# A feature network on one core: tile 0 in two transfers, eight tile pairs in seven products instead of seven, two pairs' low parts made by transfers instead of one

## The chip, the cores and the metric

One core of a Trainium2 chip runs the whole kernel. The metric is the device time of one execution in microseconds (us), as the median of several runs. Engines are named as in the profile: PE is TensorE's matrix unit, DVE is VectorE, ACT is ScalarE, POOL is GpSimd and SP is SyncE, which here only issues transfers.

## The reference

White and black features (512 x 5120 each) go through the same weights `W_ft` (256 x 5120), are clipped to 0..1, joined, and go through three small layers. Nearly all the work is the first line below, two products of 512 x 5120 by 5120 x 256.

```python
wh = jnp.clip(white_features @ W_ft.T, 0.0, 1.0)
bh = jnp.clip(black_features @ W_ft.T, 0.0, 1.0)
x = jnp.concatenate([wh, bh], axis=1)
x = jax.nn.relu(x @ W1.T + b1)
x = jax.nn.relu(x @ W2.T + b2)
return (x @ W3.T + b3) * side_to_move[:, None]
```

## The kernel before

The inner dimension of 5120 is cut into 40 tiles of 128. A tile is 128 partitions of 1280 numbers: 256 columns of weights, 512 of white features, 512 of black (640 KB). Tiles live in a ring of eight slots (`raw`, `high`, `low`), and SP loads tile t into slot t mod 8 when the low parts of tile t-8 are made.

A single precision product is made from three products of rounded parts: ACT rounds a tile (`split_high`, line 260, into `high`), DVE makes the rest, raw minus high (`split_low`, line 303, or line 373 for two tiles at once, into `low`), and PE adds high x high, high x low and low x high into four banks `acc`. A tile is 12 matmuls of 512 columns (line 427), a pair of tiles 24.

The string `PAIRS` says how each of the 20 pairs is worked:

- `C`: DVE makes both low parts in one instruction (line 373), PE does 24 matmuls.
- `S`: the pair is a 2 x 2 block product in seven products instead of eight, so 21 matmuls (lines 469 to 471). For it DVE makes sums and differences of raw blocks (lines 314, 320, 328, in `make_sums`), ACT rounds them (line 284, in `split_sums`), and DVE makes their low parts (line 363) besides those of the tiles themselves.
- `D`: DVE makes only the low parts of the weights (line 368). For the features ACT writes minus the rounded value into `low` (line 273), and a transfer that POOL issues (line 251) adds the raw features from memory on top. PE does 24 matmuls and waits for the transfer (`raw_added`).

Every engine works its list in program order. If an `S` is followed by a `D`, ACT does the `D` pair's roundings and negations before it rounds the `S` pair's sums. ACT writes a slot only after PE has used what it held (`tile_used`). POOL issues the transfers of `D` pairs first and then the loads of the small parameters (line 255).

The first eight tiles come in finer steps. Tile 0 is loaded in four transfers (weights, two halves of white, black), tiles 1 and 2 in two each, the others whole (lines 214 to 219). Tiles 0 to 3 are also rounded, subtracted and multiplied by pieces (`PIECES`, `tile_in_pieces`), each piece counted in `high_ready` and `low_ready`. The last pair (19) is multiplied bank by bank (`grouped`, line 523), with the clip and the small layers interleaved behind it.

Of the kernel before, what the change touches and what calls it, by code (L numbers as in the profile page):

```python
# [16 lines left out]
BATCH = 512  # L17
IN = 5120
H = 256
# [4 lines left out]
ROW = H + SIDES * BATCH  # L24
# [10 lines left out]

PAIRS = "CCCCSCCSDSSCCCSSCSCC"
SEVENS = [p for p, kind in enumerate(PAIRS) if kind == "S"]
LAST = KT // 2 - 1  # L40
SUM_BUFS = 2
# [6 lines left out]
BLACK = slice(H + BATCH, ROW)  # L48
# [7 lines left out]
FINE = 4  # L56
PIECES = [[W_COLS, slice(H, H + BATCH // 2), slice(H + BATCH // 2, H + BATCH), BLACK]] \
    + [[W_COLS, WHITE, BLACK]] * (FINE - 1) + [[WHOLE]] * (RING - FINE)

ARRIVALS = [PIECES[0]] + [[slice(0, H + BATCH), BLACK]] * 2  # L60
COMES_IN = [[0, 1, 2, 3], [0, 0, 1], [0, 0, 1]]

PARAMS_AFTER = 2 * RING
EXTRA = sum(len(p) for p in PIECES) - RING
# [16 lines left out]
def split_through(t):  # L81

    if t < RING:
        return sum(len(p) for p in PIECES[:t + 1])
    return t + 1 + EXTRA


def columns(t):

    return SINGLES if PAIRS[t // 2] == "S" and t % 2 == 0 else WHOLE  # L90


def transferred(t):
    return PAIRS[t // 2] == "D"

# [6 lines left out]
def feature_net_kernel(  # L102
# [22 lines left out]
    with ctx:  # L125
        def sb(name, shape, dt=f32):
            return ctx.enter_context(nc.sbuf_tensor(name, shape, dt))
# [4 lines left out]
        def sem(name):  # L132
            return ctx.enter_context(nc.semaphore(name))

        raw_flat = sb("raw", [P, RING * ROW])
        raw = raw_flat[:, :].rearrange("p (s n) -> p s n", s=RING)
        high = sb("high", [P, RING, ROW], f32r)
# [31 lines left out]

        piece_loaded = [[sem(f"piece_loaded{t}_{i}") for i in range(len(a))] for t, a in enumerate(ARRIVALS)]  # L170
        raw_loaded = [sem(f"raw_loaded{s}") for s in range(RING)]
        high_ready = sem("high_ready")
        low_ready = sem("low_ready")
        tile_used = sem("tile_used")
        negated = sem("negated")
# [22 lines left out]
        def loaded(t):  # L198

            turn, s = divmod(t, RING)  # L200
            return (turn if s < len(ARRIVALS) else turn + 1) * 16

# [10 lines left out]
        @block.sync  # L213
        def _(sync):
            for s, arrivals in enumerate(ARRIVALS):
                for i, cols in enumerate(arrivals):
                    sync.dma_start(raw[:, s, cols], packed_v[:, s, cols]).then_inc(piece_loaded[s][i], 16)  # L217
            for s in range(len(ARRIVALS), RING):
                sync.dma_start(raw[:, s, :], packed_v[:, s, :]).then_inc(raw_loaded[s], 16)
            for t in range(RING, KT):  # L220

                sync.wait_ge(low_ready, split_through(t - RING))
                if transferred(t - RING):

                    sync.wait_ge(negated, transfers_through(t - RING))
                sync.dma_start(raw[:, t % RING, :], packed_v[:, t, :]).then_inc(raw_loaded[t % RING], 16)

            sync.wait_ge(row_done, 1)
            sync.dma_start(out, out_sb[:, :]).then_inc(out_stored, 16)
            sync.wait_ge(out_stored, 16)  # L230
# [26 lines left out]
        @block.scalar  # L257
        def _(act):
            def split_high(s, cols):
                nc.scalar.activation(high[:, s, cols], raw[:, s, cols], ACT.Copy).then_inc(high_ready, 1)  # L260

            for s in range(RING):
                for i, cols in enumerate(PIECES[s]):
                    act.wait_ge(piece_loaded[s][COMES_IN[s][i]] if s < len(ARRIVALS) else raw_loaded[s], 16)
                    split_high(s, cols)
            def split_pair(p):
                for t in (2 * p, 2 * p + 1):
                    s = t % RING
                    act.wait_ge(raw_loaded[s], loaded(t))

                    act.wait_ge(tile_used, t - RING + 1)
                    if transferred(t):
                        nc.scalar.activation(low[:, s, BOTH], raw[:, s, BOTH], ACT.Copy,  # L273
                                             scale=-1.0).then_inc(negated, 1)
                    split_high(s, columns(t))

            def split_sums(k):
                b = k % SUM_BUFS
                if k >= SUM_BUFS:

                    act.wait_ge(tile_used, 2 * SEVENS[k - SUM_BUFS] + 2)
                for cols, made in zip(SUM_PARTS, PART_MADE):
                    act.wait_ge(sum_made, k * SUM_STEPS + made)
                    nc.scalar.activation(sums_high[:, b, cols], sums[:, b, cols],  # L284
                                         ACT.Copy).then_inc(sums_high_ready, 1)

            for p in range(RING // 2, KT // 2):

                if PAIRS[p] != "D" or PAIRS[p - 1] != "S":
                    split_pair(p)  # L290
                if PAIRS[p] == "S":
                    if PAIRS[p + 1] == "D":
                        split_pair(p + 1)
                    split_sums(SEVENS.index(p))


            act.wait_ge(tile_used, 2 * SEVENS[-1] + 1)
            nc.scalar.activation(shared[:, 1, :], p1[:, :], ACT.Copy).then_inc(p1_copied, 1)

        @block.vector  # L300
        def _(dve):
# [39 lines left out]

            nc.vector.memset(zeros[:, :], 0.0).then_inc(zeros_ready, 1)

            pieces_done = 0
            for s in range(RING):
                for cols in PIECES[s]:
                    pieces_done += 1
                    dve.wait_ge(high_ready, pieces_done)
                    split_low(s, cols)
            for p in range(RING // 2, KT // 2):  # L350
                u, v = 2 * p, 2 * p + 1
                su = u % RING
                if PAIRS[p] == "S":
                    k = SEVENS.index(p)
                    b = k % SUM_BUFS
                    make_sums(k)
                    for t in (u, v):
                        dve.wait_ge(high_ready, split_through(t))
                        split_low(t % RING, columns(t))
                    for i, cols in enumerate(SUM_PARTS):  # L360

                        dve.wait_ge(sums_high_ready, k * len(SUM_PARTS) + i + 1)
                        nc.vector.tensor_tensor(sums_low[:, b, cols], sums[:, b, cols],  # L363
                                                sums_high[:, b, cols].bitcast(f32),
                                                ALU.subtract).then_inc(sums_low_ready, 1)
                elif PAIRS[p] == "D":
                    dve.wait_ge(high_ready, split_through(v))
                    nc.vector.tensor_tensor(low[:, su:su + 2, W_COLS], raw[:, su:su + 2, W_COLS],
                                            high[:, su:su + 2, W_COLS].bitcast(f32),
                                            ALU.subtract).then_inc(low_ready, 2)  # L370
                else:
                    dve.wait_ge(high_ready, split_through(v))
                    nc.vector.tensor_tensor(low[:, su:su + 2, :], raw[:, su:su + 2, :],  # L373
                                            high[:, su:su + 2, :].bitcast(f32), ALU.subtract).then_inc(low_ready, 2)

# [41 lines left out]
        def _(pe):  # L417
# [23 lines left out]
            def tile_in_pieces(s):  # L441

                before = split_through(s) - len(PIECES[s])
                features = PIECES[s][1:]
                for i, at in enumerate(features):
                    side, c = divmod(at.start - H, BATCH)
                    cols = slice(c, c + at.stop - at.start)

                    pe.wait_ge(high_ready, before + i + 2)
                    for hb in range(HB):  # L450
                        product(s, side, hb, high, high, cols)
                    if i == 0:

                        pe.wait_ge(low_ready, before + 1)
                    for hb in range(HB):
                        product(s, side, hb, low, high, cols)
                for i, at in enumerate(features):
                    side, c = divmod(at.start - H, BATCH)
                    cols = slice(c, c + at.stop - at.start)

                    pe.wait_ge(low_ready, before + i + 2)
                    for hb in range(HB):
                        last = product(s, side, hb, high, low, cols)
                last.then_inc(tile_used, 1)
# [40 lines left out]
            for s in range(FINE):  # L505
                tile_in_pieces(s)
# [89 lines left out]
```

## Time and profile before

| | us |
|---|---|
| three runs | 118.11 median (117.73 to 118.37) |
| the profiled execution | 118.48 |
| its span, first to last instruction | 116.7 |
| PE, DVE, ACT busy in that span | 112.5, 101.0, 66.7 |

The profiled execution lies 0.37 us above the median of the runs and inside their spread plus 0.11; 1.8 us of it lie outside the span. Busy time of PE counts matmuls whose ends overlap, so PE's real pace is read from the starts of matmuls that follow each other. TensorE's granted clock is 1.0 of full speed (2.4 GHz) over the whole span.

### The profile page before, as it was taken

The page shows a single profiled execution, that of the slowest core. Times are in us where ns is not written, and L with a number is a line of the kernel's source. Part 1 is how long each engine was busy: PE and PEld are TensorE (multiplying, and loading weights), DVE is VectorE, ACT ScalarE, POOL GpSimd, SP SyncE. Part 2 cuts the span into 40 slices and gives each one's busy share as a digit, 9 for nine tenths or more (in the row PEclk, how much of TensorE's full clock was granted, in tenths as well). Part 3 has the DMA queues.
Part 4 walks back from the last instruction along what each step waited for, and adds up shares of the span by engine and source line. Part 5 has one row for each costly group of instructions (what it writes and reads, how often), then busy time and mean ns, then how long its engine had stood idle before and what let it go on. Part 6 is the DMA issues. An engine that isn't in the chain of part 4 may idle for free.

```text
span 116.7 us, 1385 instructions
## 1 busy us (share of the span) xinstructions
PE 112.5 (96%) x518; PEld 89.4 (77%) x518; DVE 101.0 (87%) x115; ACT 66.7 (57%) x67; POOL 10.7 (9%) x25
## 2 busy tenths in 40 slices
PE   5999999999999999999999999999999999999983
PEld 2586878888878888888888888888888888888650
DVE  0483879899999999999999999999999999936841
ACT  4555777689999923925999309539905991000000
POOL 1000000000015000299600000000000000000000
PEclk9999999999999999999999999999999999999999
DMA  3999999999959999999682999972830000000000
GB/s 91 279 311 396 425 425 414 421 409 412 405 139 383 272 283 311 421 423 391 178 327 54 332 423 414 358 250 32 290 128 0 0 0 0 0 0 0 6 0 1
DMA packets 7294, 27.44 MB, mean 235 GB/s; under 512 B 1248, under 2 KB 1640, under 8 KB 7288
## 3 DMA queue, kind: packets, MB, share of 16 engines
q1 hardware_dynamic: 6488, 26.22, 59.6%
q0 software_dynamic: 800, 1.14, 5.0%
q8 instruction: 4, 0.07, 0.2%
q14 instruction: 2, 0.02, 0.0%
HBM read 27.35 MB, written 0.00 MB: 234 GB/s over the span
## 4 chain that ended last, share of the span: by engine, by line
PE 81%; DMA 6%; DVE 4%; ACT 3%; issue 2%; SPq 2%; DVEq 0%; ACTq 0%
PE acc L427 50%; DMA raw<-packed 6%; PE p L471 5%; PE p L469 5%; PE p L470 5%; PE acc L471 4%; PE acc L469 3%; PE acc L523 3%; PE acc L470 3%; ACT high L260 3%; DVE low L373 2%; SPq L217 2%; PE p L523 2%; PE p L533 1%; PE p L558 0%
## 5 line engine op out<-in xcount | busy, mean ns | idle before, releaser
L260 ACT ACTIVATE high<-raw 128x1280 fp32r<-128x1280 f32 (+3 forms) x49 | 46.0, 989 | 7.5 <-DMA raw<-packed 7.3
L303 DVE TENSOR_TENSOR low<-raw,high 128x1280 fp32r<-128x1280 f32 (+3 forms) x31 | 28.6, 950 | 7.2 <-ACT high L260 6.5
L427 PE MATMUL acc<-high 128*128 128x512 f32 (+1 forms) x98 | 30.7, 394 | 0.6 <-ACT high L260 0.4
L284 ACT ACTIVATE sums_high<-sums 128x1280 fp32r<-128x1280 f32 x14 | 17.9, 1276 | 21.4 <-DVE sums L328 19.7
L427 PE MATMUL acc<-high,low 128*128 128x512 f32 (+1 forms) x98 | 29.8, 385 | 0.0
L427 PE MATMUL acc<-low,high 128*128 128x512 f32 (+1 forms) x98 | 29.0, 385 | 0.0
L427 PEld LDWEIGHTS acc<-high 128*128 128x128 f32 x98 | 18.2, 189 | 6.0 <-ACT high L260 1.8
L373 DVE TENSOR_TENSOR low<-raw,high 128x2560 fp32r<-128x2560 f32 x8 | 22.2, 2816 | 0.0
L427 PEld LDWEIGHTS acc<-high,low 128*128 128x128 f32 x98 | 18.3, 188 | 3.7
L427 PEld LDWEIGHTS acc<-low,high 128*128 128x128 f32 x98 | 18.1, 188 | 3.7
L363 DVE TENSOR_TENSOR sums_low<-sums,sums_high 128x1280 fp32r<-128x1280 f32 x14 | 20.2, 1483 | 0.0
L320 DVE TENSOR_TENSOR sums<-raw 128x1024 f32<-128x1024 f32 x7 | 8.5, 1219 | 0.4 <-DMA raw<-packed 0.4
L469 PE MATMUL p<-sums_high 128*128 128x512 f32 x21 | 8.2, 389 | 0.0
L470 PE MATMUL p<-sums_low,sums_high 128*128 128x512 f32 x21 | 8.2, 389 | 0.0
L471 PE MATMUL p<-sums_high,sums_low 128*128 128x512 f32 x21 | 8.2, 389 | 0.0
L314 DVE TENSOR_TENSOR sums<-sums,raw 128x512 f32<-128x512 f32 (+1 forms) x14 | 6.2, 483 | 0.0
L314 DVE TENSOR_TENSOR sums<-raw,sums 128x512 f32<-128x512 f32 (+1 forms) x14 | 6.2, 483 | 0.0
L251 POOL DMA_DIRECT2D low<-packed x2 | 1.9, 970 | 34.3 <-ACT low L273 34.3
L471 PEld LDWEIGHTS p<-sums_high,sums_low 128*128 128x128 f32 x21 | 3.9, 188 | 0.8
L470 PEld LDWEIGHTS p<-sums_low,sums_high 128*128 128x128 f32 x21 | 3.9, 188 | 0.8
L469 PEld LDWEIGHTS p<-sums_high 128*128 128x128 f32 x21 | 3.9, 188 | 0.8
L328 DVE TENSOR_TENSOR sums<-raw 128x256 f32<-128x256 f32 x7 | 2.9, 417 | 0.0
(77 smaller groups left out, 97.5 us busy)
## 6 DMA issues: line engine op xcount, KB each, us to landing
raw<-packed SPq DMA_DIRECT2D x37, 640.0 KB, 8.4
low<-packed POOLq DMA_DIRECT2D x2, 512.0 KB, 10.1
raw<-packed SPq DMA_DIRECT2D x3, 256.0 KB, 4.3
raw<-packed SPq DMA_DIRECT2D x2, 384.0 KB, 5.2
raw<-packed SPq DMA_DIRECT2D x3, 128.0 KB, 2.2
w_sb<-w1t POOLq DMA_DIRECT2D x1, 64.0 KB, 5.6
w_diag<-w2t POOLq DMA_DIRECT2D x4, 4.0 KB, 4.0
w_diag<-w3t POOLq DMA_DIRECT2D x4, 0.1 KB, 3.9
```

Of the source, the lines that this page charges most:

```text
L260: nc.scalar.activation(high[:, s, cols], raw[:, s, cols], ACT.Copy).then_inc(high_ready, 1)
L284: nc.scalar.activation(sums_high[:, b, cols], sums[:, b, cols], ACT.Copy).then_inc(sums_high_ready, 1)
L303: nc.vector.tensor_tensor(low[:, s, cols], raw[:, s, cols], high[:, s, cols].bitcast(f32), ALU.subtract).then_inc(low_ready, 1)
L314: nc.vector.tensor_tensor(dst, in0, in1, op).then_inc(sum_made, 1)
L320: nc.vector.tensor_tensor(t13, raw[:, u:u + 2, BLACK], raw[:, u, BOTH].rearrange("p (i n) -> p i n", i=2), ALU.subtract).then_inc(sum_made, 1)
L363: nc.vector.tensor_tensor(sums_low[:, b, cols], sums[:, b, cols], sums_high[:, b, cols].bitcast(f32), ALU.subtract).then_inc(sums_low_read ...
L373: nc.vector.tensor_tensor(low[:, su:su + 2, :], raw[:, su:su + 2, :], high[:, su:su + 2, :].bitcast(f32), ALU.subtract).then_inc(low_ready, 2)
L427: return nc.tensor.matmul(acc[side * HB + hb][:, cols], w[:, s, hb * P:(hb + 1) * P], x[:, s, start + cols.start:start + cols.stop], start ...
L469: nc.tensor.matmul(to[:, :], w_high, x_high, start=first, stop=False)
L470: nc.tensor.matmul(to[:, :], w_high, x_low, start=False, stop=False)
L471: return nc.tensor.matmul(to[:, :], w_low, x_high, start=False, stop=stop)
L523: last = nc.tensor.matmul(to[:, cols], w[:, s, hb * P:(hb + 1) * P], x[:, s, x_cols], start=first, stop=(w is low and s == RING - 1))
```

## The change

`PAIRS` changes in six places: pair 8 from `D` to `S`, 9 from `S` to `D`, 11 from `C` to `S`, 12 from `C` to `D`, 15 from `S` to `C`, 16 from `C` to `S`. From pair 4 on there are then eight `S`, six `C` and two `D`, where there were seven, eight and one. Tile 0 comes in two transfers (weights with half of white, the rest), tiles 1 to 7 whole. The weights of tiles 0 to 3 are rounded by DVE with a copy instead of by ACT, and DVE waits for its own copy before it subtracts; PE waits for the new semaphore `weights_rounded` besides `high_ready`.

```diff
-PAIRS = "CCCCSCCSDSSCCCSSCSCC"
+PAIRS = "CCCCSCCSSDSSDCSCSSCC"
-ARRIVALS = [PIECES[0]] + [[slice(0, H + BATCH), BLACK]] * 2
-COMES_IN = [[0, 1, 2, 3], [0, 0, 1], [0, 0, 1]]
+ARRIVALS = [[slice(0, H + BATCH // 2), slice(H + BATCH // 2, ROW)]]
+COMES_IN = [[0, 0, 1, 1]]
+def rounded_through(t):
+
+    return split_through(t) - min(t + 1, FINE)
...
+        weights_rounded = sem("weights_rounded")
...
                 for i, cols in enumerate(PIECES[s]):
+                    if s < FINE and i == 0:
+                        continue
                     act.wait_ge(piece_loaded[s][COMES_IN[s][i]] if s < len(ARRIVALS) else raw_loaded[s], 16)
...
-                for cols in PIECES[s]:
-                    pieces_done += 1
-                    dve.wait_ge(high_ready, pieces_done)
+                for i, cols in enumerate(PIECES[s]):
+                    if s < FINE and i == 0:
+                        dve.wait_ge(piece_loaded[s][0] if s < len(ARRIVALS) else raw_loaded[s], 16)
+                        nc.vector.tensor_copy(high[:, s, cols], raw[:, s, cols]).then_inc(weights_rounded, 1)
+                        dve.wait_ge(weights_rounded, s + 1)
+                    else:
+                        dve.wait_ge(high_ready, rounded_through(s) - len(PIECES[s]) + i + 1)
                     split_low(s, cols)
...
+                pe.wait_ge(weights_rounded, s + 1)
...
-                    pe.wait_ge(high_ready, before + i + 2)
+                    pe.wait_ge(high_ready, rounded + i + 1)
```

The other waits on `high_ready` count with `rounded_through` instead of `split_through`, because ACT now counts four pieces fewer.

## Rows read from the trace of the kernel before

**Rows 1.** The page, busy time by engine.
```profile
PE 112.5 (96%) x518; PEld 89.4 (77%) x518; DVE 101.0 (87%) x115; ACT 66.7 (57%) x67; POOL 10.7 (9%) x25
```
**Rows 2.** Timeline of PE: start us, us, line, tiles, count, idle before.
```profile
3.85 0.76 PE L427 MATMUL acc<-high 128*128 128x256 f32 x2
...
32.29 0.39 PE L471 MATMUL acc<-high,sums_low 128*128 128x512 f32 x1
32.73 0.73 PE L427 MATMUL acc<-high 128*128 128x512 f32 x2
33.29 0.62 PE L427 MATMUL acc<-low,high 128*128 128x512 f32 x2
...
99.50 0.62 PE L427 MATMUL acc<-high 128*128 128x512 f32 x2
...
104.94 0.39 PE L523 MATMUL acc<-high 128*128 128x512 f32 x1
```
**Rows 3.** Timeline of DVE, the same columns: pairs 4 to 9, and line 389.
```profile
21.83 1.23 DVE L320 TENSOR_TENSOR sums<-raw 128x1024 f32<-128x1024 f32 x1 [0.43 <-DMA raw<-packed]
...
29.86 5.55 DVE L373 TENSOR_TENSOR low<-raw,high 128x2560 fp32r<-128x2560 f32 x2
35.33 1.22 DVE L320 TENSOR_TENSOR sums<-raw 128x1024 f32<-128x1024 f32 x1
...
40.54 2.89 DVE L363 TENSOR_TENSOR sums_low<-sums,sums_high 128x1280 fp32r<-128x1280 f32 x2
43.35 0.69 DVE L368 TENSOR_TENSOR low<-raw,high 128x512 fp32r<-128x512 f32 x1
43.95 1.22 DVE L320 TENSOR_TENSOR sums<-raw 128x1024 f32<-128x1024 f32 x1
...
105.14 0.69 DVE L389 TENSOR_TENSOR shared<-acc,shared 128x512 f32<-128x512 f32 x1 [2.07 <-PE acc L427]
```
**Rows 4.** Timeline of ACT at the arrival of tile 2.
```profile
10.02 1.46 ACT L260 ACTIVATE high<-raw 128x256 fp32r<-128x256 f32 x3 [1.95 <-DMA raw<-packed]
```
**Rows 5.** Stretches: length, busy time by engine, granted clock, DMA share, GB/s.
```profile
1.90:6.50 4.60, 4.22 (x16) 2.39 (x15) 1.83 (x4) 2.00 (x5) 0.00 (x0) 1.00 0.94 281
6.50:8.50 2.00, 2.00 (x12) 1.70 (x11) 1.55 (x4) 1.54 (x3) 0.00 (x0) 1.00 0.86 288
...
10.00:20.00 10.00, 9.84 (x42) 7.53 (x41) 8.01 (x10) 8.03 (x10) 0.00 (x0) 1.00 1.02 419
...
63.50:66.00 2.50, 2.50 (x13) 2.07 (x12) 2.50 (x2) 1.71 (x2) 0.00 (x0) 1.00 0.86 227
```
**Rows 6.** SP's queue by stretch (0:10.0, 62.7:70.5, 62.7:71.7): packets, MB, share.
```profile
q1 hardware_dynamic: 1251, 2.48, 76.2%
...
q1 hardware_dynamic: 530, 2.47, 86.2%
...
q1 hardware_dynamic: 646, 2.98, 88.7%
```
**Rows 7.** Line 226, its two issues at 65.6 and 65.9 (tiles 32, 33).
```profile
L226 SPq DMA_DIRECT2D raw<-packed x2: 328/380/432, 65.6 to 65.9; - x2
...
DMA to landing us min/median/max: 4.6/5.2/5.8
```
**Rows 8.** Timeline of ACT around pairs 7 and 8.
```profile
32.98 1.06 ACT L273 ACTIVATE low<-raw 128x1024 fp32r<-128x1024 f32 x1 [0.23 <-DMA raw<-packed]
...
37.22 2.58 ACT L284 ACTIVATE sums_high<-sums 128x1280 fp32r<-128x1280 f32 x2
39.70 1.89 ACT L260 ACTIVATE high<-raw 128x640 fp32r<-128x640 f32 x2
```
**Rows 9.** Line 251, POOL's two transfers, issue to landing.
```profile
DMA to landing us min/median/max: 8.9/10.1/11.3
```
**Rows 10.** Groups by form: busy us, mean ns, idle before and its releasers.
```profile
L399 DVE TENSOR_SCALAR clipped<-clipped 128x256 f32<-128x256 f32 x2 | 0.6, 296 | 0.2
...
L303 DVE TENSOR_TENSOR low<-raw,high 128x256 fp32r<-128x256 f32 x6 | 2.6, 425 | 5.5 <-ACT high L260 5.4
```

More of the change, by code:

```diff
@@ L342, in _ @@
             nc.vector.memset(zeros[:, :], 0.0).then_inc(zeros_ready, 1)
-            pieces_done = 0
             for s in range(RING):
-                for cols in PIECES[s]:
-                    pieces_done += 1
-                    dve.wait_ge(high_ready, pieces_done)
+                for i, cols in enumerate(PIECES[s]):
[5 more added lines that the diff above has]
+                        dve.wait_ge(high_ready, rounded_through(s) - len(PIECES[s]) + i + 1)
                     split_low(s, cols)
@@ L357, in _ @@
                     for t in (u, v):
-                        dve.wait_ge(high_ready, split_through(t))
+                        dve.wait_ge(high_ready, rounded_through(t))
                         split_low(t % RING, columns(t))
@@ L366, in _ @@
                 elif PAIRS[p] == "D":
-                    dve.wait_ge(high_ready, split_through(v))
+                    dve.wait_ge(high_ready, rounded_through(v))
                     nc.vector.tensor_tensor(low[:, su:su + 2, W_COLS], raw[:, su:su + 2, W_COLS],
@@ L371, in _ @@
                 else:
-                    dve.wait_ge(high_ready, split_through(v))
+                    dve.wait_ge(high_ready, rounded_through(v))
                     nc.vector.tensor_tensor(low[:, su:su + 2, :], raw[:, su:su + 2, :],
@@ L444, in tile_in_pieces @@
                 features = PIECES[s][1:]
+                rounded = rounded_through(s) - len(features)
+                pe.wait_ge(weights_rounded, s + 1)
                 for i, at in enumerate(features):
```

## The prediction

> **What bounds the kernel now.** I read the page's busy times first: PE fills 96% of the span and DVE 87% [rows 1], so either may set the end, and shares don't say which. The chain of waits runs through PE nearly everywhere; its one detour behind the start ends at PE's wait for DVE at 32.73 [rows 2]. So I read the two timelines side by side.
>
> PE's pace comes from starts: 24 products of a plain pair take 104.94 - 99.50 = 5.44, or 0.227 each [rows 2]. A pair in seven products has 21 of them, 4.76. From its first product at 3.85 to the last pair at 104.94 PE works twelve plain pairs and seven in seven products, 435 x 0.227 = 98.6 in 101.1 us [rows 2]: 2.5 us are waits. From 32.73 to 104.94 lie 318 products, 72.1 of 72.2 us, so all these waits lie before 32.73.
>
> DVE's pace, start to start: an `S` pair costs 43.35 - 35.33 = 8.02, a `D` pair 43.95 - 43.35 = 0.60, a `C` pair (35.33 - 29.86) / 2 = 2.74 [rows 3]. From 21.83 on, where it waits for tile 9 to land, no instruction of DVE shows idle time ahead of it until line 389, which waits 2.07 us for PE. So there are two full lists side by side: PE's, and DVE's, which starts when tile 9 lands. PE is behind DVE, so PE sets the end, and the reader is to see how small that lead is: DVE needs more time than PE for an `S` (8.02 against 4.76) and wins it back in `C` and `D` (2.74 and 0.60 against 5.44).
>
> **The pairs on PE.** One `S` more saves 3 x 0.227 = 0.68. Of the 2.5 us of waits (0 to 2.5 are the bounds) I take 1.0 as removable, and the rest as tile 0's, whose last columns come no earlier. If only PE counted, the last pair would begin near 103.3 instead of 104.94.
>
> **The pairs on DVE.** From its start s (21.83 before) to the end of pair 18, DVE's list was 7 x 8.02 + 7 x 2.74 + 0.60 = 75.9. It becomes 8 x 8.02 + 5 x 2.74 + 2 x 0.60 = 79.06, so 3.1 longer. What PE can do then follows from two places.
>
> First pair 11, now `S`. The pairs ahead of it on DVE are four `S` (4, 7, 8, 10), two `C` (5, 6) and `D` 9: 4 x 8.02 + 2 x 2.74 + 0.60 = 38.16, so it runs from s + 38.16 to s + 46.18. PE needs the first half of its sums' low parts; that instruction starts at 40.54 - 35.33 = 5.21 after the pair's start and takes half of 2.89, about 1.5 [rows 3], so it is there at s + 38.16 + 6.75 = s + 44.9. Behind it stand 15 products (3.40), the last nine also waiting for the second half at s + 46.3, which is just when they are reached; pair 11 ends on PE at s + 48.4. Pairs 12 to 17 are three plain and three in seven: 3 x 5.44 + 3 x 4.76 = 30.6, so pair 18 could start at s + 79.0.
>
> Second, pair 18 itself: its low parts end 0.08 behind the next start on DVE (2.82 long, 2.74 apart) and PE starts 0.05 later, as at 32.73 against 29.86 + 2.74 [rows 2, 3]. That is s + 79.06 + 0.13 = s + 79.2. Both places say the same: PE has lost its lag and waits for DVE. A restart costs 0.1 (33.29 - 32.73 = 0.56, for two products that take 0.45) [rows 2]. With 5.44 for pair 18, the last pair starts at s + 84.7.
>
> At the old s this is 106.5, against 104.94: **1.6 us slower**. Every microsecond by which tile 9 lands earlier comes off that; call it g. The tail behind is the same, and DVE still has time for its sums ahead of line 389: pair 19's low parts end 2.9 ahead of PE's last pair (s + 81.8 against s + 84.7) where it was 4.4 (s + 78.7 against s + 83.1), so of the 2.07 idle there 0.5 is left [rows 3]. PE's own list would decide again only at g near 3 (106.5 - 103.3).
>
> **The start: how large is g.** Tiles 3 to 9 land one behind the other at the pace of the transfers, 419 GB/s, 1.57 us a tile [rows 5], so g is what the first tiles win. SP issues four transfers fewer, but issue is not the limit: a transfer spends 4.6 to 5.8 us from issue to landing even in a quiet stretch, against 0.33 to 0.43 of issue [rows 7]. Two things count.
>
> (a) Bytes moved. Before, 2.48 MB had moved at 10.0 [rows 6], 8.1 us after the first bytes at 1.9 (the stretches are cut at first bytes); in 1.9 to 6.5 and 6.5 to 8.5 the engines are about 0.9 busy but move only 281 and 288 GB/s, with rows of 1 to 3 KB [rows 5]. The same bytes in whole tiles from an idle queue took 7.0 us (first byte 63.5, 2.47 MB at 70.5) [rows 6]. That is 1.1 less. Tile 0 keeps rows of 2 and 3 KB: its 0.66 MB at 281 instead of 419 GB/s would take back 0.7. But the stream of whole tiles also begins slowly, at 227 GB/s for 2.5 us [rows 5], so tile 0 can lose little against it. Bounds 0.4 and 1.1; I take 0.9, near the upper row.
>
> (b) Bytes moved but not yet landed. At 10.02 the first part of tile 2 is there [rows 4], so 1.70 MB have landed of 2.48: 0.78 MB in unfinished transfers. In the stream of whole tiles, tile 33 lands at 65.9 + 5.8 = 71.7 [rows 7]; 2.62 MB have landed of 2.98: 0.36 MB [rows 6]. If the new start keeps that, another 0.42 MB / 419 GB/s = 1.0 us is won; if the deep queue brings the backlog again, nothing. [rows 4] and [rows 7] show one each; between them I take the middle, 0.5.
>
> So g lies between 0.4 and 2.1 by these rows, and I take 1.4: 1.6 - 1.4 = **0.2 slower**.
>
> A rule of the Trainium skill speaks against (a). "DMA: Bandwidth & Descriptors", Why small descriptors are slow, gives a fixed cost of about 3 cycles a packet on 32-byte beats: estimated from that page, a 1 KB row loses 9% and a 5 KB row 2%, which over the first three tiles is about 0.1 us. By it the sum without (b) would be 1.5 slower. The rows disagree, 281 to 288 GB/s against 419, but they cannot by themselves separate row length from the start of a stream, since whole tiles also ran at 227 GB/s for their first 2.5 us [rows 5].
>
> **The rest, hidden.** DVE's four copies of weights are not in this trace: between the one-input L399 of that width, 0.296, and the subtraction, 0.425 [rows 10]; I take 0.30, as it has one input. Ahead of these subtractions DVE waits 5.4 us for ACT [rows 10], which covers 4 x 0.30; without the cover tile 3's would add 0.3 to PE's start of tile 4, where PE has slack against DVE. ACT gives up four roundings and then isn't asked earlier. PE's first product waits for 256 KB instead of two times 128; tile 0's end hangs on its second transfer, which ends with the same last byte as before. A loss up to 1 us there is hidden, because PE then waits less for DVE at pair 11.
>
> Pair 9's transfers: ACT rounds pair 7's sums when DVE has made them, 3.1 into the pair, until 39.6 and tiles 16 and 17 until 41.4 (2.5 and 1.8 long [rows 8]), then needs 4.24 for two negations and two roundings (37.22 - 32.98) [rows 8]. POOL issues near 43.1 and 45.0; with 8.9 and 11.3 to landing [rows 9] they are there at 52.0 and 56.3, less g. PE reaches tile 18 near 53.3 (32.73 + 4 x 2.72 + 2 x 4.76 and the restart) and tile 19 near 56.0, less about 0.5. So they are in time at g = 1.4, and 1.3 us of lateness would vanish in the wait at pair 11. ACT is free for pair 8's sums at 45.6 and rounds them by 48.1; DVE wants the first at 48.6. Pair 12 repeats this with a quieter queue. All this costs nothing; if the cover goes, each us late beyond it costs one.
>
> **Rivals.** *DVE's longer list outruns its head start.* One mechanism, at pairs 11 and 18: slower by over 0.5% when g is under 1.0. With the backlog back and g = 0.8 the time is 0.8 more, 118.9; if row length buys nothing (a start costs what it costs) and g = 0.3, 1.3 more, 119.4. For it: the backlog of 0.78 MB and the slow start at 63.5; against: 288 GB/s still 5 to 7 us behind the first byte, where rows of 5 KB had 419. Chance 0.33, of which 0.1 for row length. That last case is the one that the Trainium skill's rule, named above, would give.
>
> *The head start is larger.* With g = 2.2, both parts at their upper ends, it is 0.6 less, 117.5. For it: the rows of the quiet stream; against: the queue is deeper here than at 62.7. Chance 0.17. *PE alone decides* (the edit gives all it says, 1.6 less, 116.5) wants g near 3; no row shows that. Chance 0.03.
>
> *Late transfers* at pairs 9 or 12 beyond the cover: by the landing times above, no; if one took 14 us instead of 11.3, about 1 us more. A few per cent, inside the slower chance.
>
> **How the numbers follow.** In this profiled execution (118.48) the sum gives 118.7; its excess over the median, 0.37, is taken as scatter, so against the median 118.11 the forecast is 118.3. About 0.5%, 0.59 us, is what a measurement can tell from no change. Same (g between 1.0 and 2.2) has 0.47, slower 0.33, faster 0.17 + 0.03 = 0.20. The range runs from 117.4 (g = 2.3, just past the rows' upper end) to 119.3 (g = 0.4, the lower end).
>
> **What would show it.** In the profile after: DVE's first L320 earlier than 21.83, by g, and no gap behind it until pair 19; `S` at 8.02; PE waiting for DVE within pair 11 (1 us or so in all) and before pair 18; no wait of PE on a transfer; GB/s in the first 8 us above 281. I am wrong if DVE shows gaps behind ACT's sums at pairs 8 or 11, if PE waits at pairs 9 or 12 for `raw_added`, or if tile 9 lands outside 19.5 to 21.0.

## The result, and the profile after

The changed kernel takes 118.92 us (median of 20 runs, 117.90 to 119.91) against 118.05 (20 runs, 117.59 to 118.53): a ratio of 1.0062, with a 95% interval from 1.0042 to 1.0083. The profiled execution takes 118.94, its span 117.2, and the granted clock is 1.0. The forecast was 118.3, so the time lies inside the range and 0.6 above the forecast: 0.2 slower was said, 0.87 was measured. In all ratios the executions more than 1.5% above their kernel's fastest are left out (two of experiment 2 at 121.1 and 121.5, the one of 122.75 in experiment 5, which is the one profiled there, and the one of 119.91 of the changed kernel).

The page after, busy time by engine and the chain that ended last, and under them the chain of the kernel before:

```profile
PE 112.0 (96%) x515; PEld 88.7 (76%) x515; DVE 104.8 (89%) x128; ACT 68.7 (59%) x67; POOL 12.4 (11%) x27
PE 41%; DVE 29%; DMA 19%; issue 4%; SPq 4%; ACT 1%; DVEq 0%
...
PE 81%; DMA 6%; DVE 4%; ACT 3%; issue 2%; SPq 2%; DVEq 0%; ACTq 0%
```

PE is as full as before [rows 1], and reading only this line one would call it the bound again. The chain says otherwise: 29% of it is DVE's, where it was 4%. DVE's timeline after (start us, us, line, tiles, count, idle before) answers to [rows 3]:

```profile
20.61 1.23 DVE L328 TENSOR_TENSOR sums<-raw 128x1024 f32<-128x1024 f32 x1 [0.45 <-DMA raw<-packed]
...
28.64 5.55 DVE L384 TENSOR_TENSOR low<-raw,high 128x2560 fp32r<-128x2560 f32 x2
34.11 1.22 DVE L328 TENSOR_TENSOR sums<-raw 128x1024 f32<-128x1024 f32 x1
...
42.13 1.22 DVE L328 TENSOR_TENSOR sums<-raw 128x1024 f32<-128x1024 f32 x1
...
50.15 0.68 DVE L379 TENSOR_TENSOR low<-raw,high 128x512 fp32r<-128x512 f32 x1
...
96.94 5.54 DVE L384 TENSOR_TENSOR low<-raw,high 128x2560 fp32r<-128x2560 f32 x2
...
105.62 0.69 DVE L400 TENSOR_TENSOR shared<-acc,shared 128x512 f32<-128x512 f32 x1 [0.61 <-PE acc L438]
```

The list begins at s = 20.61, so g in this pair of profiles is 21.83 - 20.61 = 1.22. An `S` still costs 42.13 - 34.11 = 8.02. The row at 105.62 is the first behind 20.61 with idle time ahead of it: 0.61, where it was 2.07. So DVE works from 20.61 to 105.0 without a pause. PE's timeline after answers to [rows 2]:

```profile
8.61 0.70 PE L438 MATMUL acc<-high 128*128 128x512 f32 x2 [0.94 <-ACT high L266]
...
64.13 0.50 PE L482 MATMUL acc<-high 128*128 128x512 f32 x1 [0.19 <-DVE low L311]
...
65.53 0.50 PE L482 MATMUL p<-sums_high 128*128 128x512 f32 x1 [0.44 <-DVE sums_low L374]
...
69.11 0.62 PE L438 MATMUL acc<-high 128*128 128x512 f32 x2
...
99.48 0.39 PE L484 MATMUL acc<-high,sums_low 128*128 128x512 f32 x1
99.81 0.74 PE L438 MATMUL acc<-high 128*128 128x512 f32 x2
...
105.42 0.39 PE L536 MATMUL acc<-high 128*128 128x512 f32 x1
```

PE waits for DVE twice within pair 11 (64.13 and 65.53) and once more ahead of pair 18: the next start was due at 99.48 + 0.23 = 99.71, pair 18's low parts end at 96.94 + 2.82 = 99.76, and PE starts at 99.81. The last pair starts at s + 84.81. The row at 8.61 is one that the prediction did not have: PE waits 0.94 for tile 1. ACT's timeline shows why, and behind it stand three stretches (columns as in [rows 5]) and SP's queue up to 9.3 (as in [rows 6]):

```profile
7.84 1.15 ACT L266 ACTIVATE high<-raw 128x512 fp32r<-128x512 f32 x2 [2.33 <-DMA raw<-packed]
9.40 1.16 ACT L266 ACTIVATE high<-raw 128x512 fp32r<-128x512 f32 x2 [0.41 <-DMA raw<-packed]
```
```profile
1.90:6.50 4.60, 4.60 (x18) 2.81 (x17) 2.17 (x5) 1.48 (x4) 0.00 (x0) 1.00 0.97 315
6.50:8.50 2.00, 1.17 (x8) 0.69 (x6) 0.63 (x2) 0.66 (x2) 0.00 (x0) 1.00 0.93 341
8.50:10.00 1.50, 1.39 (x6) 1.21 (x7) 1.50 (x4) 1.09 (x3) 0.00 (x0) 1.00 1.00 389
```
```profile
q1 hardware_dynamic: 671, 2.44, 77.3%
```

The transfers do move more: 315 and 341 GB/s where it was 281 and 288, and 2.44 MB by 9.3 where 2.48 took until 10.0. But tile 1, now one transfer of 640 KB, is not there before 7.84.

**Two laws.** A profiled execution in which PE meets no other wait is told by two sums, of which the larger is the time. DVE's sum is s + 98.33, with 98.33 = 118.94 - 20.61 from the changed kernel; the old list is 3.14 shorter (one `S` and one `D` more, two `C` fewer: 8.02 + 0.60 - 2 x 2.74), so 95.19; with a third `D` in place of a `C` it is 2.14 shorter and, from experiment 3, has a wait of 0.28, so 96.47. PE's sum is the start of tile 1's products + 109.50, from experiment 2 (117.93 - 8.43), and 0.68 less with eight `S`. The rest of the table is not fitted:

| profiled execution | s | tile 1 on PE | DVE's sum | PE's sum | measured |
|---|---|---|---|---|---|
| changed kernel | 20.61 | 8.61 | 118.94 | 117.4 | 118.94 |
| 1, pairs only | 21.18 | 10.32 | 119.5 | 119.1 | 119.52 |
| 4, old transfers | 21.05 | 8.05 | 119.4 | 116.9 | 119.37 |
| 9, tile 1 in two | 20.10 | 8.49 | 118.4 | 117.3 | 118.46 |
| 5, three in flight | 24.45 | 9.84 | 122.8 | 118.7 | 122.75 |
| 2, start only | 20.75 | 8.43 | 115.9 | 117.93 | 117.93 |
| 2b, the same again | 21.75 | 9.88 | 116.9 | 119.4 | 119.41 |
| 8, start, tile 1 in two | 20.22 | 7.58 | 115.4 | 117.1 | 117.00 |
| 3, a third `D` | 20.79 | 8.85 | 117.3 | 117.7 | 117.72 |

The kernel before stands outside this table. Its first product of tile 1:

```profile
7.94 0.62 PE L427 MATMUL acc<-high 128*128 128x512 f32 x2
```

The two sums give 117.0 (21.83 + 95.19) and 117.4 (7.94 + 109.50), and it took 118.48. In it DVE holds PE at an earlier place, pair 5, whose low parts are there just when PE starts it at 32.73 [rows 2, 3]; behind that PE has no wait. So the old pairs have a third sum, s + 96.65 (118.48 - 21.83), and s came straight into the time of this execution too. In 2, 2b and 8 the third sum lies under PE's (117.4, 118.4 and 116.9). If PE's pace behind pair 5 is the same in every execution, s was at most 118.05 - 96.65 = 21.40 in the median one of the kernel before. Experiments 10 and 11 are left out of the table because PE waits for adding transfers there.

### The profile page after: what moved, and what is told of

It reads as the page before. It is cut to its first block, busy times and chain, and to the rows that moved or that the text cites. A ratio compares the mean times of both kernels' runs of the same rounds, so it can differ in the third digit from the quotient of the medians.

```text
span 117.2 us, 1399 instructions
## 1 busy us (share of the span) xinstructions
PE 112.0 (96%) x515; PEld 88.7 (76%) x515; DVE 104.8 (89%) x128; ACT 68.7 (59%) x67; POOL 12.4 (11%) x27
## 4 chain that ended last, share of the span: by engine, by line
PE 41%; DVE 29%; DMA 19%; issue 4%; SPq 4%; ACT 1%; DVEq 0%
PE acc L438 19%; DMA raw<-packed 19%; DVE sums_low L374 8%; DVE low L311 7%; DVE sums L322 5%; DVE sums L328 4%; PE acc L536 3%; SPq L225 3%; PE p L482 3%; PE p L484 3%; PE p L483 3%; DVE low L384 2%; PE acc L483 2%; PE acc L482 2%; PE acc L484 2%
## 5 line engine op out<-in xcount | busy, mean ns | idle before, releaser
L266 ACT ACTIVATE high<-raw 128x1280 fp32r<-128x1280 f32 (+3 forms) x45 | 44.3, 1030 | 7.9 <-DMA raw<-packed 7.8
L292 ACT ACTIVATE sums_high<-sums 128x1280 fp32r<-128x1280 f32 x16 | 20.2, 1272 | 21.2 <-DVE sums L336 19.4
L311 DVE TENSOR_TENSOR low<-raw,high 128x1280 fp32r<-128x1280 f32 (+3 forms) x33 | 30.5, 959 | 1.2 <-ACT high L266 0.7
L438 PE MATMUL acc<-high 128*128 128x512 f32 (+1 forms) x90 | 27.9, 392 | 0.9 <-ACT high L266 0.9
L438 PE MATMUL acc<-high,low 128*128 128x512 f32 (+1 forms) x90 | 27.4, 387 | 0.0
L438 PE MATMUL acc<-low,high 128*128 128x512 f32 (+1 forms) x90 | 26.5, 384 | 0.0
L374 DVE TENSOR_TENSOR sums_low<-sums,sums_high 128x1280 fp32r<-128x1280 f32 x16 | 23.1, 1479 | 0.0
L438 PEld LDWEIGHTS acc<-high 128*128 128x128 f32 x90 | 16.7, 191 | 5.6 <-DVE high L356 2.1
L384 DVE TENSOR_TENSOR low<-raw,high 128x2560 fp32r<-128x2560 f32 x6 | 16.7, 2812 | 0.0
L257 POOL DMA_DIRECT2D low<-packed x4 | 3.6, 910 | 56.5 <-ACT low L281 56.5
```

Source lines behind the costliest of these rows:

```text
L257: gpsimd.dma_start(low[:, t % RING, BOTH], packed_v[:, t, BOTH], accum_op=ALU.add).then_inc(raw_added[t % RING], 16)
L311: nc.vector.tensor_tensor(low[:, s, cols], raw[:, s, cols], high[:, s, cols].bitcast(f32), ALU.subtract).then_inc(low_ready, 1)
L438: return nc.tensor.matmul(acc[side * HB + hb][:, cols], w[:, s, hb * P:(hb + 1) * P], x[:, s, start + cols.start:start + cols.stop], start ...
```

## Experiments

The theory: the new pairs make DVE's list 3.1 longer, DVE then sets the end, and only an earlier s pays that back (s is the start of DVE's first sums). The rivals: PE or the adding transfers set the end, and, for the start, that the depth of the queue decides when tiles land. There is no experiment 6.

**1. The pairs without the start.** Before, with the new string.

```diff
-PAIRS = "CCCCSCCSDSSCCCSSCSCC"
+PAIRS = "CCCCSCCSSDSSDCSCSSCC"
```

> The kernel before with only the new order of pairs (tile 0 in four transfers, ACT rounds all weights, as before). Theory (DVE's list decides from the landing of tile 9): DVE's first sums stay near 21.8, the last pair starts 84.8 later, at 106.6 instead of 104.9, so 1.6 us slower than before (about 119.7) and 0.7 or more slower than the changed kernel. Rival (the pairs cost nothing, the new start costs): within 0.3 us of before.

Measured: 119.43 (6 runs, 119.21 to 119.70), ratio 1.011 (1.009 to 1.013). DVE and PE:

```profile
21.18 1.22 DVE L320 TENSOR_TENSOR sums<-raw 128x1024 f32<-128x1024 f32 x1 [0.43 <-DMA raw<-packed]
```
```profile
105.99 0.39 PE L523 MATMUL acc<-high 128*128 128x512 f32 x1
```

105.99 is s + 84.81, as in the changed kernel and 0.1 from the s + 84.7 of the prediction. The pairs alone cost 119.43 - 118.06 = 1.37; with the old start and the same sum at s = 21.83 it would be 1.7. So s = 21.83 was a late execution: the medians of experiments 1 and 4 less 98.33 put s with the old transfers at 21.1 and 21.4, and the third sum puts the median of the kernel before at 21.40 or less. With the old transfers only the profile of experiment 7 is as late (21.90). In the profile of experiment 1 PE's sum is close behind (119.1), because PE's products of tile 0 were slow: two of them took from 6.74 to 7.76.

**2. The start without the pairs**, with two profiles.

```diff
-PAIRS = "CCCCSCCSSDSSDCSCSSCC"
+PAIRS = "CCCCSCCSDSSCCCSSCSCC"
```

> The changed kernel with the old order of pairs: only the start is changed. Theory: DVE's list is 3.1 us shorter and never decides behind pair 5, so PE decides; the last pair starts 0.2 us earlier than before (pair 5 at 32.5 instead of 32.7), and the time is 0.2 less than before, 117.8 to 118.0. If the head start of DVE were worth its 1.2 us here too, 1.2 less. Rival (the new start costs): slower than before by 0.5 or more.

Measured: a ratio of 1.0033 (1.0002 to 1.0064); ten runs from 117.73 to 119.28, half of them at 118.35 or less and half at 118.77 or more. The expected gain is missing. The profiled one, 117.93, is among the shorter five; the second profile was to show a longer one:

> The run with only the new start once more, for a profile of a late execution if it is one (half of them were near 119). Theory: if it is late, PE's products behind tile 1 start later by as much as the time is longer than 117.9, and tile 1 lands later by that. Rival: the start is as in the first profile and PE waits somewhere behind pair 5.

It took 119.41. Tile 1's arrival at ACT and its first product, in the first profile and then in the second:

```profile
7.63 1.15 ACT L266 ACTIVATE high<-raw 128x512 fp32r<-128x512 f32 x2 [1.86 <-DMA raw<-packed]
8.43 0.68 PE L438 MATMUL acc<-high 128*128 128x512 f32 x2
```
```profile
9.10 1.15 ACT L266 ACTIVATE high<-raw 128x512 fp32r<-128x512 f32 x2 [3.56 <-DMA raw<-packed]
9.88 0.69 PE L438 MATMUL acc<-high 128*128 128x512 f32 x2 [1.63 <-ACT high L266]
```

Tile 1 is 1.47 later, its products 1.45, the whole 1.48. With the old pairs PE has no slack to hide this in. The bytes were not late: by 7.6, when tile 1 was there in the first profile, SP's queue had moved 1.85 MB in the first and 1.98 in the second, and by 9.0 2.51 MB in the second, where tiles 0 and 1 together are 1.31. So it was not for want of bytes moved that tile 1 landed late; at least 0.67 of the 1.98 MB belonged to later tiles. The mean granted clock does not sort the ten runs: it was 1.0 at 119.25 and 0.992 at 118.78.

**3. DVE relieved.** The changed kernel with pair 6 as a third `D`, which takes 2.74 - 0.60 from DVE's list.

```diff
-PAIRS = "CCCCSCCSSDSSDCSCSSCC"
+PAIRS = "CCCCSCDSSDSSDCSCSSCC"
```

> The changed kernel with pair 6 turned from C to D, so eight S, five C and three D: DVE's list is 2.14 us shorter ahead of pair 11. Theory: PE no longer waits at pairs 11 and 18 and decides alone; the last pair starts at 32.5 + 71.4 = 103.9, so 1.5 us faster than the changed kernel and 1.0 faster than before (about 117.1). Rival (transfers that add are what costs, or the extra S does): no gain, and PE waits for raw_added at pair 6 or 9.

Measured: 117.64 (12 runs, 117.43 to 118.56), ratio 0.9974 (0.9950 to 0.9998), so 1.3 under the changed kernel by the medians, 0.5 above the 117.1 expected. In its profile PE waits at 8.85 for tile 1 and nowhere later; DVE waits once, for ACT:

```profile
31.91 0.69 DVE L379 TENSOR_TENSOR low<-raw,high 128x512 fp32r<-128x512 f32 x1 [0.28 <-ACT high L266]
```

It is the plainest sign that DVE decided: less work for DVE and more for POOL's transfers, and the time falls until PE's own list is reached (its sum is 117.7 here, with tile 1 late).

**4. The old transfers, with the rest of the change.**

```diff
-ARRIVALS = [[slice(0, H + BATCH // 2), slice(H + BATCH // 2, ROW)]]
-COMES_IN = [[0, 0, 1, 1]]
+ARRIVALS = [PIECES[0]] + [[slice(0, H + BATCH), BLACK]] * 2
+COMES_IN = [[0, 1, 2, 3], [0, 0, 1], [0, 0, 1]]
```

> The changed kernel with the old eight first transfers (tile 0 in four, tiles 1 and 2 in two), DVE still rounding the weights of tiles 0 to 3. It parts the head start: if the transfers give it, DVE's first sums go back to near 21.8 and the time is about that of the run with only the pairs (1.2 slower than the changed kernel in a profile with first sums at 20.6). If DVE's rounding gives it, the first sums stay near 20.6 and the time near the changed kernel's.

Measured: 119.70 (6 runs, 119.37 to 119.90), ratio 1.0129 (1.0108 to 1.0151). So the transfers are worth 119.70 - 118.92 = 0.78, and the whole start 119.43 - 118.92 = 0.51; that DVE's rounding takes 0.27 back is not shown, since the intervals of experiments 1 and 4 overlap. s is 21.05 in its profile, between the 20.6 and 21.8 of the expectation, so the profile alone does not part the two; the bytes do, with 2.20 MB moved by 9.3 as in the kernel before (2.19) and 2.44 in the changed kernel. Its stretches:

```profile
1.90:6.50 4.60, 4.60 (x16) 2.97 (x15) 2.26 (x5) 1.58 (x4) 0.00 (x0) 1.00 0.93 273
6.50:8.50 2.00, 2.00 (x12) 1.63 (x11) 1.25 (x3) 1.26 (x2) 0.00 (x0) 1.00 0.91 298
```

The first 8 us again move 273 and 298 GB/s. By the Trainium skill, "DMA: Bandwidth & Descriptors", Why small descriptors are slow, the estimate in the prediction was 0.1 us for these rows. The runs do not agree: 0.78 for the transfers as a whole, though they can't say whether it is the rows or the number of transfers.

**5. A shallow queue.** SP waits, for tiles 4 to 10, until the tile three places ahead has landed.

```diff
             for s in range(len(ARRIVALS), RING):
+                if s > 3:
+                    sync.wait_ge(raw_loaded[s - 3], 16)
...
+                if t < RING + 3:
+                    sync.wait_ge(raw_loaded[t - 3], 16)
```

> The changed kernel, but SP issues tile t (up to tile 10) only when tile t-3 has landed, so that three transfers are in flight at most. Theory (a deep queue builds the backlog of moved but unlanded bytes): the backlog at the first sums falls from 0.59 MB to 0.36 or so, DVE's first sums come 0.5 earlier than 20.6, and the time is 0.5 less than the changed kernel's. Rival (the backlog belongs to the engines, not to the queue): first sums at 20.6 or later, up to 1 us where the queue runs dry, and the time moves with them one for one.

Measured: 122.01 (4 runs, 120.53 to 122.75), ratio 1.0299 (1.0244 to 1.0354). ACT and DVE, and two stretches:

```profile
9.07 1.15 ACT L270 ACTIVATE high<-raw 128x512 fp32r<-128x512 f32 x2 [3.64 <-DMA raw<-packed]
...
16.58 1.27 ACT L270 ACTIVATE high<-raw 128x1280 fp32r<-128x1280 f32 x1 [1.57 <-DMA raw<-packed]
```
```profile
24.45 1.23 DVE L332 TENSOR_TENSOR sums<-raw 128x1024 f32<-128x1024 f32 x1 [1.82 <-DMA raw<-packed]
```
```profile
8.50:10.00 1.50, 0.16 (x1) 0.19 (x2) 0.90 (x3) 0.93 (x2) 0.00 (x0) 1.00 0.60 249
10.00:20.00 10.00, 10.00 (x45) 8.26 (x45) 8.08 (x13) 6.52 (x9) 0.00 (x0) 1.00 0.94 319
```

Only tiles 0 to 3 were under way, and tile 1 was still not there before 9.07. So in this execution the depth of the queue is not what made it late; the shallow queue only starves the transfers (319 GB/s where it was 420), and s slips to 24.45. The backlog at the first sums was 0.52 MB (7.07 moved, 6.55 in tiles 0 to 9), near the 0.59 of the changed kernel and not the 0.36 expected. The theory of the deep queue falls.

**7. The third `D` with the old start.**

```diff
-PAIRS = "CCCCSCCSDSSCCCSSCSCC"
+PAIRS = "CCCCSCDSSDSSDCSCSSCC"
```

> The kernel before (its start untouched) with eight S, five C and three D (pair 6 a D). Theory: DVE reaches pair 11's second sums at its start + 44.2 and pair 18 at + 77.1; from a start at 21.4 to 21.8 that is just when PE gets there, so PE decides and the last pair starts 0.7 earlier than before: 117.4. If DVE's start is 1 us later it decides and the gain is gone. Rival (the adding transfers cost by themselves): no gain, and PE waits for raw_added.

Measured: 118.63 (12 runs, 117.91 to 119.41), ratio 1.006 (1.0032 to 1.0089): a miss by 1.2. In its profile DVE decides (s = 21.90, and 21.90 + 96.47 = 118.4 against 118.43 measured). PE's sum is 8.37 + 108.8 = 117.2, with the wait at pair 5 still to come (the third sum less 0.68, 117.9). With this start three `D` are not enough. Half of the runs were longer than the profiled one, though, and an s of 21.40 would give 117.9; what held them is not shown. The adding transfers are a rival that this profile does not exclude: the second one of pair 6 landed at 40.9 (issued at 32.1, 8.8 to landing), and PE took it up at 41.09.

**8. The start without the pairs, tile 1 in two transfers** (white and weights, then black), to take away the wait of experiment 2.

```diff
-PAIRS = "CCCCSCCSSDSSDCSCSSCC"
+PAIRS = "CCCCSCCSDSSCCCSSCSCC"
-ARRIVALS = [[slice(0, H + BATCH // 2), slice(H + BATCH // 2, ROW)]]
-COMES_IN = [[0, 0, 1, 1]]
+ARRIVALS = [[slice(0, H + BATCH // 2), slice(H + BATCH // 2, ROW)], [slice(0, H + BATCH), BLACK]]
+COMES_IN = [[0, 0, 1, 1], [0, 0, 1]]
```

> The run with only the new start (old order of pairs), but tile 1 again in two transfers. Theory for the scatter of that run (117.7 to 119.3): PE decides there, so late runs must be late in the start, where PE waits for all of tile 1 before its first product of it; with tile 1 in two transfers the median falls to 117.8 and the scatter to that of before (0.9). Rival (the scatter comes from elsewhere): median and scatter stay, 118.8 and 1.5.

Measured: 117.28 (7 runs, 116.84 to 117.61), ratio 0.994 (0.9914 to 0.9965): the quickest version here by the medians, ahead of both kernels, and 0.5 under the 117.8 expected. ACT gets tile 1 in two steps, and PE goes on without a wait:

```profile
6.20 0.63 ACT L266 ACTIVATE high<-raw 128x512 fp32r<-128x512 f32 x1 [0.69 <-DMA raw<-packed]
7.58 0.63 ACT L266 ACTIVATE high<-raw 128x512 fp32r<-128x512 f32 x1 [0.75 <-DMA raw<-packed]
```
```profile
7.58 0.62 PE L438 MATMUL acc<-high 128*128 128x512 f32 x2
```

The shorter rows of tile 1 cost nothing in this execution: 2.47 MB had moved by 9.3 and s was 20.22.

**9. The changed kernel with the same repair.** Only the last four lines of the diff above.

> The changed kernel with tile 1 in two transfers; the same edit took 1.5 us off the run with only the new start. Theory: here DVE decides from pair 11 on, so PE's earlier start with tile 1 is lost again in its waits at pairs 11 and 18, and the time follows DVE's first sums alone (98.3 above them): with sums at 20.2 it is 118.5. Rival (the late tile 1 is what makes the changed kernel slow): 117.3 or less.

Measured: 118.85 (12 runs, 118.10 to 119.36), ratio 1.006 (1.0031 to 1.0089), as the changed kernel. The time is DVE's sum (118.4 against 118.46 in the profile), and PE waits for DVE at pair 11:

```profile
65.03 0.50 PE L482 MATMUL p<-sums_high 128*128 128x512 f32 x1 [0.44 <-DVE sums_low L374]
```

In this profile PE had little to hand back: two products of tile 0 took from 6.20 to 7.05 where experiment 8 took from 5.73 to 6.19, at a granted clock of 1.00 in both, and PE began tile 1 at 8.49, against 8.61 in the changed kernel. That the gain at tile 1 is lost behind DVE rests on the medians and on the two sums. The same repair is worth about 1.1 with the old pairs (ratios 1.0033 and 0.994, so 0.93% of 118) and nothing that can be measured with the new.

**10 and 11. The repair with a third and a fourth `D`** (pair 6; pairs 6 and 13).

```diff
-PAIRS = "CCCCSCCSSDSSDCSCSSCC"
+PAIRS = "CCCCSCDSSDSSDCSCSSCC"    # 10
+PAIRS = "CCCCSCDSSDSSDDSCSSCC"    # 11
```

> The same with pair 6 as a third D. Theory: DVE's list is 1.8 shorter (2.14 less 0.35 that it waits for ACT at pair 6), so DVE and PE come to pairs 11 and 18 together; last pair near 102.8 to 103.2, 116.5 to 116.9, faster than the run with only the start and tile 1 in two (117.3). Rival (the third pair's adding transfers cost): 117.3 or more.

> The same with pair 13 as a fourth D. Theory: DVE is another 2.14 ahead of pair 18, but not of pair 11, which stays the tie: within 0.2 us of the run with three D, and less scatter. Rival: PE waits for pair 13's transfers, 0.5 us or more slower.

Measured: 117.69 (12 runs, 117.22 to 118.38), ratio 0.9982 (0.9957 to 1.0006), and 119.06 (6 runs, 118.91 to 119.12), ratio 1.0098 (1.0071 to 1.0125). Both miss; the rival, late adding transfers, is true in both. PE in 10, then PE in 11, then DVE in 11:

```profile
41.09 0.70 PE L438 MATMUL acc<-high 128*128 128x512 f32 x2 [1.10 <-DMA low<-packed]
```
```profile
41.09 0.70 PE L438 MATMUL acc<-high 128*128 128x512 f32 x2 [1.09 <-DMA low<-packed]
...
77.40 0.70 PE L438 MATMUL acc<-high 128*128 128x512 f32 x2 [0.67 <-DMA low<-packed]
```
```profile
75.41 2.83 DVE L384 TENSOR_TENSOR low<-raw,high 128x2560 fp32r<-128x2560 f32 x1 [0.71 <-ACT high L266]
...
79.68 1.23 DVE L328 TENSOR_TENSOR sums<-raw 128x1024 f32<-128x1024 f32 x1 [1.44 <-DMA raw<-packed]
```

In both, the second transfer of pair 6 landed only at 40.9 to 41.0 (issued at 30.8 and 30.2, 10.2 and 10.7 to landing): in 10 that eats the start that the repair won. In experiment 3 it took 8.5 from 31.0 and was in time, so a `D` at pair 6 is not late in every execution. With four `D`, loads and ACT fall behind too.

## Why the prediction came out so

**The bound.** Right. "PE has lost its lag and waits for DVE": shown by the waits at 64.13, 65.53 and 99.81 and by experiments 1, 3 and 9. Its sums hold to 0.1: pair 11 ends at 69.11 = s + 48.5 (said: s + 48.4), pair 18 starts at s + 79.20 (s + 79.2), the last pair at s + 84.81 (s + 84.7). The idle time left ahead of pair 19's sums, now line 400, is 0.61 (0.5).

**The price of the pairs.** Said 1.6. With the same s in both kernels it is 98.33 - 96.65 = 1.68; at the medians of experiment 1 it was 1.37. Why the two differ by 0.3 is not shown: s, or PE's start in the kernel before, may lie elsewhere in the median execution than in the profile.

**The head start g: the mis-sized term.** Said 1.4, of which 0.9 for bytes moved earlier, (a), and 0.5 for a smaller backlog of bytes moved but not yet landed, (b). At the medians g is smaller: 0.51 for the whole start (119.43 - 118.92), 0.78 for the transfers. What SP's queue had moved, read as in [rows 6], tells (a) from (b): by 20.0, and 0.1 ahead of s less the 6.55 MB of tiles 0 to 9, which is the backlog when tile 9 has landed.

| start | profiled executions | MB by 20.0 | backlog, MB |
|---|---|---|---|
| old transfers | before, 1, 4, 7 | 6.67, 6.74, 6.65, 6.69 | 0.84, 0.65, 0.49, 0.89 |
| new, tile 1 whole | changed, 2, 2b, 3 | 6.93, 6.96, 7.06, 7.14 | 0.59, 0.69, 1.19, 0.87 |
| new, tile 1 in two | 8, 9, 10, 11 | 6.96, 7.07, 7.00, 6.98 | 0.47, 0.52, 0.64, 0.40 |

(a) holds: every execution with the new transfers is ahead of every one with the old, and the changed kernel's four are ahead by 0.33 MB on the mean, 0.8 us at 419 GB/s (said 0.9). (b) does not: the backlog scatters by as much as it was to shrink (0.42), and its mean is 0.72 MB with the old transfers and 0.84 with those of the changed kernel. So the step that failed is (b), half a microsecond taken from one reading of the backlog at the start and one in a quiet stretch. Without it the sum is 1.6 - 0.9 = 0.7 slower, 118.8, and 118.92 was measured. That the two profiles show 1.22, near the 1.4, is luck: the profiled execution of the kernel before had a large backlog and that of the changed kernel a small one. Taking 0.37 of the profiled execution off as scatter was sound, since s came straight into the time of the kernel before too; but an s read from one execution does not give g. Without the execution left out, the changed kernel's runs spread over 1.7 us, where they spread over 0.9 before.

The time is that of the rival "DVE's longer list outruns its head start", which named 118.9 at g = 0.8, with a chance of 0.33 against the 0.47 of the forecast. Its condition came true, as the backlog did not shrink; the cause given for it, "if the deep queue brings the backlog again", fell with experiment 5.

**The start on PE.** The prediction let PE lose "up to 1 us there", hidden by the wait at pair 11. PE waits 0.94, and the medians of experiment 9 and of the changed kernel say that this is hidden. But the prediction spoke of tile 0's second transfer; the loss came from tile 1, whose single transfer is there 1.3 behind the first part of two (7.84 against 6.54 before), so "no wait of PE on a transfer" did not hold. With the old pairs it decides the time (experiments 2 and 8).

**The hidden parts.** DVE's four copies of weights:

```profile
L356 DVE CAST high<-raw 128x256 fp32r<-128x256 f32 x4 | 1.2, 291 | 4.1 <-DMA raw<-packed 4.1
```

They cost 0.291 each (said 0.30). ACT rounds pair 8's sums at 44.50 (said 45.6 less g, so 44.4). The adding transfers of pairs 9 and 12 land 6.3 to 8.6 behind their issue, below the 8.9 to 11.3 of [rows 9], and PE waits for none.

**What stays open.** Why tile 1's single transfer lands anywhere from 7.6 to 9.1 in executions of one kernel, and whether long rows or fewer transfers raise the first 8 us from 281 to 315 GB/s. Experiment 8, with more and shorter rows than the changed kernel and as many bytes moved, speaks against row length alone. Open too is why PE's products of tile 0 are slow in some executions (experiments 1 and 9), which goes into the column "tile 1 on PE" as a late tile 1 does.

## What to carry to other kernels

Where two engines' full lists lie within 2 us of each other over the whole span, add up the slower engine's list from the event that starts it, here one tile's landing: one edit can swap the two, and from then on each microsecond of that landing is a microsecond of the time. Read such a start from several executions, not from one, and part what scatters from what the edit moves: here the bytes moved by a given moment told old and new transfers apart in all twelve executions, and the landing of one tile did not. And a repair is tested in the version in which its engine decides: two transfers for tile 1 were worth 1.1 us with the old pairs and nothing with the new.

## What was not expected of the hardware

A transfer of 640 KB, third in a queue that had just started, landed between 7.6 and 9.1 us after the start of the span in executions of the same kernel, with the same tile 0 ahead of it (3.5 to 3.6 and 4.6 to 4.8) and at 9.1 with a shallow queue too; cut in two, its parts landed at 6.2 and 7.6 in experiment 8. Where it landed late, as many bytes had moved as where it landed early (1.98 against 1.85 MB by 7.6), at least 0.67 MB of them in later tiles. The time from an adding transfer's issue to its landing had a median of 6.9 us with four of them in the changed kernel and 7.3 in experiment 9, 8.6 to 9.4 with six (experiments 3, 7 and 10) and 10.4 with eight; but the two of the kernel before took 8.9 and 11.3, so their number alone does not set it.
